# A fused four-layer kernel: statistics of x1 taken in attention, gate and up between the transposes of the quantised MLP, state space tables made inside the long convolution

**Trace summary.** The page is one execution under the profiler, slowest core; times in us unless marked ns, Lnnn a source line. Parts: engine busy times, 40 slices in busy tenths (PEclk is TensorE's granted clock), DMA queues, the critical chain, the costliest instruction groups (busy, mean ns, idle before and its releaser), DMA issues. The chain is left out here.

```text
span 4613.9 us, 92328 instructions
## 1 busy us (share of the span) xinstructions
PE 3890.0 (84%) x30123; PEld 3422.8 (74%) x30123; DVE 3381.8 (73%) x6943; ACT 2270.6 (49%) x3901; POOL 1438.9 (31%) x1190
## 2 busy tenths in 40 slices
PE   2499999999999758888888886777688799879997
PEld 0388888888888558888888885555566699869997
DVE  7677777777777589999999977888455566466665
ACT  2266666666666434433343335767566344334332
POOL 0133333333323112222222220000000254458886
PEclk9899999999999879999999987888799899989998
DMA  1366666666666401111111112333899676533221
GB/s 56 119 178 185 185 184 187 181 186 187 182 186 180 116 26 49 41 48 48 48 42 47 48 37 90 109 109 100 276 322 331 196 224 211 167 99 102 95 95 64
DMA packets 675080, 615.40 MB, mean 133 GB/s; under 512 B 35488, under 2 KB 665504, under 8 KB 666784
## 3 DMA queue, kind: packets, MB, share of 16 engines
q1 hardware_dynamic: 670368, 580.48, 42.6%
q10 hardware_dynamic: 4608, 33.56, 1.8%
HBM read 368.80 MB, written 244.06 MB: 133 GB/s over the span
## 5 line engine op out<-in xcount | busy, mean ns | idle before, releaser
L631 DVE TENSOR_REDUCE at_negmax<-at_ps 128x2 f32<-128x512 f32 x1024 | 705.6, 689 | 370.5 <-PE at_ps L429 367.7
L538 ACT ACTIVATE at_probs<-at_ps 128x512 f32<-128x512 f32 x1024 | 615.9, 602 | 500.9 <-PE at_ps L433 500.5
L429 PE MATMUL at_ps<-at_ks,at_qs 96*128 96x256 f32 x2048 | 590.3, 311 | 14.6 <-DMA at_qs<-at_mT 6.8
L433 PE MATMUL at_ps<-at_qs,at_ks 98*128 98x256 f32 x2048 | 536.6, 284 | 1.3 <-ACT at_probs L538 0.7
L429 PEld LDWEIGHTS at_ps<-at_ks,at_qs 96*128 96x128 f32 x2048 | 389.0, 191 | 125.9 <-DVE at_negmax L631 62.7
L2632 POOL TENSOR_TENSOR tm_g_lo<-tm_ge,tm_g_hi 128x512 fp32r<-128x512 f32 x256 | 422.8, 1686 | 73.2 <-DVE tm_g_hi L2676 73.2
L1011 ACT ACTIVATE fp_sg<-fp_ps 128x352 f32<-128x352 f32 x256 | 119.5, 467 | 615.0 <-PE fp_ps L926 615.0
L433 PEld LDWEIGHTS at_ps<-at_qs,at_ks 98*128 98x128 f32 x2048 | 390.8, 191 | 4.0 <-ACT at_probs L538 3.2
L2609 ACT ACTIVATE tm_ge<-tm_ps,tm_b1c 128x512 f32<-128x512 f32 x256 | 176.9, 691 | 292.2 <-PE tm_ps L2568 292.2
L1057 POOL TENSOR_TENSOR fp_xq<-fp_s,fp_nsc 128x512 f32<-128x512 f32 x64 | 68.0, 1062 | 782.7 <-DVE fp_s L1208 782.7
L926 PE MATMUL fp_ps<-fp_gu_hi,fp_xT_hi 128*128 128x352 f32 x1024 | 280.5, 358 | 7.0 <-DVE fp_hx L1218 5.6
(11 more groups left out here) (316 smaller groups left out, 10668.1 us busy)
## 6 DMA issues: line engine op xcount, KB each, us to landing
rows<-at_qk_hi SPq DMA_DIRECT2D x512, 128.0 KB
at_qs<-rows SPq DMA_DIRECT2D x256, 192.0 KB, 3.7
at_ks<-rows SPq DMA_DIRECT2D x256, 192.0 KB, 4.6
rows<-at_qk_lo SPq DMA_DIRECT2D x256, 128.0 KB
xs<-cv_xo SPq DMA_DIRECT2D x16, 2048.0 KB, 9.3
lc_xg<-xs SPq DMA_DIRECT2D x32, 1024.0 KB, 10.9
lc_toep<-kpad SPq DMA_DIRECT2D x32, 1024.0 KB, 7.5
ys<-lc_yo ACTq DMA_DIRECT2D x32, 1024.0 KB, 8.6
```

The source lines that it names most:

```text
L429: return mm(ps[:, h % 2, q * CHUNK:q * CHUNK + CHUNK], qs[0:ROWS, p, h, q * P:q * P + P], ks[0:ROWS, p, h // 2, :], start=True, stop=True)
L433: return mm(ps[:, 2 + h % 2, t * CHUNK:t * CHUNK + CHUNK], ks[0:ROWS + 2, p, h // 2, t * P:t * P + P], qs[0:ROWS + 2, p, h, :], start=True ...
L538: nc.scalar.activation(probs[:, s % RING].rearrange("p t n -> p (t n)"), ps[:, 2 + s % 2, :], ACT.Exp).then_inc(s_exp, 1)
L631: v.tensor_reduce(negmax[:, h, :], ps[:, h % 2, :].rearrange("p (q k) -> p q k", q=QT), AX.X, ALU.max, negate=True).then_inc(s_max, 1)
```

**Old kernel.**

| | us |
|---|---|
| median of 3 runs | 4806.87 |
| lowest, highest of the 3 | 4613.56, 4811.38 |
| profiled execution, its own time | 4615.65 |
| profiled execution, its span in the trace | 4613.9 |

**Task.**

```python
x = L0_attn_x                                             # (16, 1024, 256) float32
x = x + attention(layernorm(x))                           # 16 heads, chunks of 256 tokens
x = x + fp4_mlp(layernorm(x))
x = x + s4d(layernorm(x))
x = x + ternary_mlp(layernorm(x))

def layernorm(x, eps=1e-5):
    m = mean(x, -1); v = var(x, -1)
    return (x - m) / sqrt(v + eps)

def fp4_mlp(x):                                           # 256 -> 704 -> 256
    gate = fp4_linear(x, w_gate); y = fp4_linear(x, w_up)
    return fp4_linear(silu(gate) * y, w_down)

def fp4_linear(x, w):                                     # both quantised to 8 levels, blocks of 16
    return einsum('bsk,nk->bsn', quant(x), quant(w))

def s4d(u):                                               # 512 channels, 8 modes each
    x, z = split(u @ W_in.T); x = silu(short_conv(x))     # 4 taps
    dtA = exp(log_dt)[:, None] * (-exp(log_A_real) + 1j * A_imag)
    Ct = (C_re + 1j * C_im) * (exp(dtA) - 1) / A
    k = 2 * real(sum_n Ct[:, n] * exp(dtA[:, n] * t))     # kernel over 1024 steps
    y = causal_conv(x, k) + D * x
    return (y * silu(z)) @ W_out.T
```

**Patch.** In attention, VectorE takes mean and variance of each chunk of x1 from the sum that is about to be stored, and keeps them in SBUF (`x1_mv`) for the next phase. The quantised MLP computes all `rstd` and `shift` values once at its start, and has no statistics in its rounds; in TensorE's list the two transposes of h are separated by a gate and up unit, and in VectorE's list `h_made(t + 1, .., 0)` comes first and `down_` comes after `h_low(t - 1, 1)`. The table phase keeps only the per-mode parameters; its loop over 32 groups moves into the long convolution: the tables of group i + 4 are made in step i, B is copied from PSUM into its spread form by ScalarE, C stays in SBUF and is spread by GpSimd, and only the kernel's terms go through DRAM. The loads of x are split into two halves.

```diff
+            def y_statistics(c, b, s):
+                if s == 0:
+                    dve.wait_ge(s_y, c + 1)
+                    for q in range(QT):
+                        last = v.bn_stats(y_stats[:, q], y[:, b, q])
+                    last.then_inc(s_ys, 1)
+                elif s == 1:
+                    dve.wait_ge(s_ys, c * 2 + 1)
+                    v.memset(hold[:], 0.0)
+                    for q in range(QT):
+                        last = v.bn_aggr(y_mv[:, q], y_stats[:, q])
+                    last.then_inc(s_ys, 1)
+                else:
+                    dve.wait_ge(s_ys, c * 2 + 2)
+                    v.tensor_copy(x1_mv[:, bass.ds(c, 1)].rearrange("p o q n -> p (o q) n"), y_mv[:])
...
                     side_piece(k, p, t, s)
+                    if 3 <= s < 6 and exists(k - 5):
+                        y_statistics(k - 5, 1 - p, s - 3)
                     other(k, p, t, s)
...
                 if exists(t - 1):
                     transpose_h(t - 1, 1 - p, 0)
-                    transpose_h(t - 1, 1 - p, 1)
                 if exists(t + 1):
                     gate_up(t + 1, 1 - p, 2)
                 if exists(t - 1):
+                    transpose_h(t - 1, 1 - p, 1)
                     down(t - 1, 0)
...
-            def normed(c, p):
-                act.wait_ge(s_sh, c + 1)
+            def normed(c, p, turn):
+                act.wait_ge(s_sh, 1)
+                act.wait_ge(s_xl[p], turn * 16 + 16)
...
-                                                bias=shift[:, p, t:t + 1], scale=rstd[:, p, t:t + 1])
+                                                bias=shift[:, t, bass.ds(c, 1)], scale=rstd[:, t, bass.ds(c, 1)])
...
+            nc.vector.tensor_scalar(veps[:], x1_mv[:, :, :, 1].rearrange("p c t -> p t c"), LN_EPS, None,
+                                    ALU.add).then_inc(s_mv, 1)
...
             def step(t, p, turn):
+                if exists(t + 1):
+                    h_made(t + 1, 1 - p, 0)
                 if exists(t) or exists(t + AHEAD):
                     scales_of(t, p)
                     units(t, p)
...
                 if exists(t + 1):
-                    h_made(t + 1, 1 - p, 0)
                     h_made(t + 1, 1 - p, 1)
                 if exists(t - 2):
                     residual(t - 2, p, turn - 1)
-                if exists(t + 4):
-                    x_shift(t + 4, p)
                 if exists(t) or exists(t + AHEAD):
                     up(t)
-                    down_(t)
                 if exists(t + 1):
                     h_made(t + 1, 1 - p, 2)
                 if exists(t - 1):
                     h_low(t - 1, 1)
-                if exists(t + 5):
-                    x_stats(t + 5, 1 - p, turn + 2 + p)
-                    x_mean(t + 5, 1 - p)
-                    x_variance(t + 5, 1 - p)
+                if exists(t) or exists(t + AHEAD):
+                    down_(t)
...
-            def step(i, p, turn):
-                sp.wait_ge(s_ct, i + 1)
-                sp.dma_start(ctab[bass.ds(i, 1)].rearrange("o p c t -> p (o c) t"), ct[:, p]).then_inc(s_cst[p], 16)
-                sp.wait_ge(s_bt, i + 1)
-                sp.dma_start(btab[bass.ds(i, 1)].rearrange("o p c t -> p (o c) t"), bt[:, p]).then_inc(s_bst[p], 16)
-                sp.wait_ge(s_ko, i + 1)
-                sp.dma_start(kpad.rearrange("(g h) t -> g h t", h=GH)[bass.ds(i, 1), :, P:].rearrange("o h t -> (o h) t"),
-                             ko[:, p]).then_inc(s_kst[p], 16)
-            steps(sp, step)
...
             def step(i, n, turn, quarter):
                 p = n % 2
                 if exists(i + XB):
                     sp.wait_ge(s_xc, i * 2 + 2)
-                    load_x(i + XB, n)
+                    load_x(i + XB, n, 0)
                 if exists(i + 2):
-                    sp.wait_ge(s_b32, i + 1)
-                    load_b(i + 2, p)
-                    sp.wait_ge(s_c4, i + 1)
-                    load_c(i + 2, p)
+                    sp.wait_ge(s_kst[p], turn * 16 + 32)
+                if exists(i + XB):
+                    load_x(i + XB, n, 1)
+                if exists(i + 2):
                     sp.wait_ge(s_tm, i + 1)
                     load_toeplitz(i + 2, p)
+                if exists(i + 4):
+                    store_kernel(i + 4, p)
...
-                if exists(i + 2):
-                    spread_c(i + 2, n, turn + 1)
+                if exists(i + 5):
+                    sines(i + 5, 1 - p)
                 act.wait_ge(s_ya, i * 2 + 2)
                 act.wait_ge(s_yd, i * 2 + 2)
                 act.dma_start(ys.rearrange("s (g h) t -> g s h t", h=GH)[bass.ds(i, 1)].rearrange("o s h t -> s (o h) t"),
                               yo[:, p]).then_inc(s_st[p], 16)
+                if exists(i + 4):
+                    tables_out(i + 4, p, turn + 2)
...
+            def tables(c, n):
...
+                v.tensor_tensor(g[:, p], sc[:, p], ex[:, bass.ds(c, 1)].to_broadcast([P, 2, P]), ALU.mult).then_inc(s_g, 1)
...
+                v.tensor_scalar(kt[:], gi, at(KI), None, ALU.mult)
+                v.tensor_scalar(ct[:, n % XB, 0], gi, at(NPI), None, ALU.mult)
+                v.tensor_scalar(ct[:, n % XB, 1], gi, at(NPR), None, ALU.mult).then_inc(s_tc, 1)
+                dve.wait_ge(s_tc, c * 2 + 2)
+                v.scalar_tensor_tensor(kc[:, p], gr, at(KR), kt[:], ALU.mult, ALU.add).then_inc(s_kc, 1)
+                v.scalar_tensor_tensor(ct[:, n % XB, 0], gr, at(PR), ct[:, n % XB, 0], ALU.mult, ALU.add)
+                v.scalar_tensor_tensor(ct[:, n % XB, 1], gr, at(NPI), ct[:, n % XB, 1], ALU.mult, ALU.add).then_inc(s_ct, 1)
...
             def step(i, n, turn, quarter):
                 p = n % 2
+                if exists(i + 4):
+                    tables(i + 4, n)
                 dve.wait_ge(s_y, i + 1)
...
                 if exists(i + 2):
                     scan(i + 2, p)
+                if exists(i + 6):
+                    angles(i + 6, p)
```

More of the change, by code:

```diff
@@ L153, in attention_phase @@
         y = sb("y", [P, 2, QT, DIM])
+        y_stats = sb("y_stats", [P, QT, 6])
+        y_mv = sb("y_mv", [P, QT, 2])
         ps = ctx.enter_context(nc.psum_tensor("at_ps", [P, 8, 512], F32))
@@ L743, in fp4_mlp_phase @@
         dn_lo = sb("dn_lo", [P, FT, DIM], F32R)
-        neg_half = sb("neg_half", [P, 2])
+        neg_half = sb("neg_half", [P, TILES])
         xl = sb("xl", [P, 2, 2, DIM])
         xr = sb("xr", [P, 2, 2, DIM])
[L747 to L752, removed]
+        veps = sb("veps", [P, 2, TILES // 2])
+        rstd = sb("rstd", [P, 2, TILES // 2])
+        shift = sb("shift", [P, 2, TILES // 2])
         hx = sb("hx", [P, 2, HX])
@@ L1072, in step @@
                     h_rescaled(t, p)
-                if exists(t + 5):
-                    rstds(t + 5, 1 - p)
+            pool.wait_ge(s_mv, 1)
+            nc.gpsimd.tensor_tensor(rstd[:].rearrange("p t c -> p (t c)"), veps[:].rearrange("p t c -> p (t c)"), neg_half[:],
+                                    ALU.pow).then_inc(s_rstd, 1)
             rounds(pool, step)
@@ L1110, in _ @@
             nc.vector.memset(w_raw[:, 2, KD * FFN:], 0.0).then_inc(s_wz, 1)
+            dve.wait_ge(s_rstd, 1)
+            nc.vector.scalar_tensor_tensor(shift[:], x1_mv[:, :, :, 0].rearrange("p c t -> p t c"), -1.0, rstd[:],
+                                           ALU.mult, ALU.mult).then_inc(s_sh, 1)
             dve.wait_ge(s_w, 96)
@@ L1141, in _ @@
             v = nc.vector
[L1143 to L1165, removed]
             def maxima(t, p):
@@ L1644, in s4_table_phase @@
         s_prms = sem("columns_stored")
[L1645 to L1662, removed]
         block = ctx.enter_context(nc.Block())
@@ L1741, in _ @@
             last.then_inc(s_inT, 1)
-            pe.wait_ge(s_prm, 1)
-            def step(i, p, turn):
-                pe.wait_ge(s_kc, i + 1)
-                if not before(i, 2):
-                    pe.wait_ge(s_bt, i - 1)
-                nc.tensor.matmul(ps[0:GH, 2 * p, 0:P], head_sum[:], kc[:, p], start=True, stop=True)
-                for c in range(2):
-                    last = nc.tensor.transpose(ps[:, 2 * p + 1, c * P:c * P + P], g[:, p, c, :], ident[:])
-                last.then_inc(s_pe, 1)
-            steps(pe, step)
         @block.vector
@@ L1895, in long_conv_phase @@
         prm = sb("prm", [P, COLS, G])
-        one = sb("one", [P, P])
+        ident = sb("ident", [P, P])
+        ramp = sb("ramp", [P, P])
+        head_sum = sb("head_sum", [P, GH])
+        d_col = sb("d_col", [GH, G])
+        ex = sb("ex", [P, G, P])
+        col = sb("col", [P, 2, COLS])
+        cols = sb("cols", [P, 2, COLS])
+        r = sb("r", [P, 2, 2, P])
+        rt = sb("rt", [P, 2, P])
+        sc = sb("sc", [P, 2, 2, P])
+        g = sb("g", [P, 2, 2, P])
+        kt = sb("kt", [P, P])
+        kc = sb("kc", [P, 2, P])
+        ko = sb("ko", [GH, 2, P])
         xg = sb("xg", [P, XB, SEGS, GH])
@@ L1911, in long_conv_phase @@
```

(186 more changed lines are left out.)

108 lines of the change are left out of this document (10 added, 98 removed).

**Forecast.** Limits taken: VectorE busiest in table loop and MLP, TensorE in attention, DMA in the long convolution. From 4615.65 us, -112 - 96 + 10 - 10 + 15 = -193 us gave about 4425 us, range 4370 to 4630 us.

**Effect.** The kernel now needs 5.2% less time.

The changed kernel is faster: the ratio of its time to that of the kernel before is 0.948 (95% interval 0.9463 to 0.9497), about 4374 to 4377 us against 4613 to 4618 us.

A forecast was written before the change was run, and what follows sets the result against it.

The forecast's parts named there:

- The table loop: Table phase at the start: 32 groups at 3.3 us, about 106 us, with the large exponential about 112 us leaving the serial path.
- The MLP: Quantised MLP: without statistics and with gate and up in TensorE's gap, rounds fall from 17.51 to about 16.0 us, 96 us less.
- The statistics: Quantised MLP rounds: statistics and their followers take 1.5 us of VectorE's 16.2 busy; 1.5 us times 64 is 96 us less.
- Attention: Attention phase: it takes over the statistics, but TensorE is the limit there, so 10 us more.
- The long convolution: Long convolution, held by DMA at 10.4 us a group: 10 us less in all, but its start costs 15 us.
- The feared reverse: Long convolution groups take 14 us, 115 us more, MLP gains only 20 us: 4615 us; within 2% was given 0.13.

**Why the prediction was right in direction and size, and wrong in its reasons for the MLP.**

**The sum.** I predicted 4425 us from 4615.65, so 190 us less; it was 240 less, at 4374 us, at the low end of the range of 4370 to 4630 us. Two stages are the main cause of the outcome: the loop over 32 groups of tables that left the start (127.5 us less up to attention, 6.7 us more in the two convolutions: with this part alone the kernel took 4496 us, 118 less), and the order of the work in the quantised MLP (with the two lists reordered and nothing else it took 4514 us, 100 less).

**The table loop: right, its size off.** I took 112 us for it. The step that failed was the count of 11 VectorE instructions a group: there are 12, so the 133 instructions in 40 us are 11.1 groups, 3.6 us each and 115 us in all. The start of the loop, with the product over 128x4096 (4.42 us), its exponential (3.62 us) and two loads of ScalarE tables (1.28 us each), took from 25.94 to 37.12 us, 11 instead of 6. Together 127 us, as measured.

**The MLP: the gain foreseen, its reason mostly wrong.** I said that rounds would go from 17.51 to 16.0 us because the statistics, 1.5 us of VectorE's 16.2, go away, and mentioned TensorE's gap beside it. The step that failed was to take the engine with the higher busy share, VectorE at 93%, for the one that sets the round; the sum had 1.5 us a round for the statistics and nothing for the reordering. The runs showed the reverse: the reordering alone took the mean round from 17.05 to 15.55 us, the statistics then took it to 15.06. That the 96 us expected came as near to the 121 measured as they did is luck, all the more as the 17.51 us were one of the longer rounds.

With the statistics out and both old orders kept, the phase took 1183.5 us, no less than the 1176.7 us with them in: VectorE fell to 86% busy and only waited more. TensorE set the round, by a wait that its own first transpose of h starts: ScalarE copies that half from PSUM (0.80 us), VectorE subtracts (0.96 us), and only then may the second transpose use the banks. TensorE stood 2.05 us there in each round, however idle VectorE was, and waited for nothing else; behind 32 of 46 of these waits the granted clock was at the lower of the two levels, so that a pair of matmuls took 0.79 instead of 0.48 us for some 3 us. Per round, of about 100 matmuls in the trace: before, 2918 matmuls in 500 us are 17.1 us, 15.0 busy and 2.1 idle; after, 3325 are 15.0 us, 14.1 busy and 0.9 idle. So 1.2 us came from less waiting and 0.9 from the clock, together 2.1 us a round.

**Two edits of which each needs the other.** Putting gate and up between the transposes fills TensorE's wait, but only if that unit's banks are free, which VectorE's list decides. In the changed kernel with TensorE's list alone put back, it took 4500 us; with VectorE's alone put back, 4504 us; with both put back, 4501 us; with both new, 4374 us. With TensorE's list old the gap of 2.0 us is back before the second transpose; with VectorE's old there is one of 2.4 us before the gate and up unit instead.

**The statistics: worth 20 us, and only behind the reordering.** Once TensorE no longer sets the round, VectorE does, at 99% busy, and what leaves its list counts. Of the 1.5 us that left, 0.5 us a round came through. Of the 1.0 us that did not, 0.65 went to a new collision: with the statistics gone and the lists new, VectorE's first small operation on the block maxima meets GpSimd's rescaling of h and takes 0.87 us; with the statistics in it took 0.21, and with the statistics gone and the lists old 0.22. With that rescaling shortened by a quarter, it took 0.27 us, and the kernel 4336 to 4342 us. Where the remaining 0.35 us went was not traced.

**The start of the MLP: 8 us more, which the prediction did not have.** All `rstd` values are now one operation of GpSimd, 20.79 us long, and VectorE stands 19.2 us before `shift`, which comes ahead of its work on the weights; that work begins 21.5 instead of 10.8 us into the phase, and the first round's block maxima come 8 us later (64.7 instead of 56.5 us). So the statistics' 20 us are 27 us less in the rounds (991.6 to 964.8 us from the first block maxima to the last), 7.5 more at the start and 1 less at the end. It also explains why the phase took 7 us more with the statistics out and the old orders (1183.5 against 1176.7 us). From these numbers up to some 8 us could be won by taking `shift` behind the weights in VectorE's list; that is an estimate, and no run tried it.

**Attention: 10 us expected, none found.** The phase took 1448.3 us with the statistics and 1445.6 before, but 1449.4 us in a kernel that did not have them and 1445.5 in one that did. That fits the reading of the prediction, that TensorE's list is the limit there (busy nine tenths, VectorE seven); no run tried it further.

**The long convolution: close.** I expected 10 us less in its steady part and 15 more at its start, 5 in all; it is 6.7. From the phase's first load to ScalarE's first copy of a result it took 26.7 us before (3258.05 to 3284.76) and 47.6 after (3011.95 to 3059.51), 21 more. From the first group's result to the last group's it took 315.7 us before and 302.4 after, 13 less (3284.83 to 3600.54, and 3059.52 to 3361.96, by VectorE's first copy of each; in the steady middle 10.1 instead of 10.5 us a group). Both terms were sized too small, the start by 6 and the groups by 3 us. DMA has a share of 1.01 there. But VectorE took 4.3 us more a group where I had expected 3.3, and at 94% it is nearly a second limit; which of the two sets the group now was not tried.

**The feared reverse.** The strongest way to no gain was said to be that the SP queue waits for each group's kernel terms and a group takes 14 us. The queue did come to wait for them (182.9 us in 280), but it waited nearly as long in the kernel before for the Toeplitz products (168.3 us in 280), and DMA was full in both (shares of 0.96 and 1.01).

**What to carry to other kernels.**

The engine with the largest busy share need not set the round. Look for the engine whose single wait comes back in every round at the same place, follow what it waits for into the other engine's list, and move both lists together: one of two coupled reorderings may be worth nothing. Taking work off an engine is worth something only once that engine's list is the limit, and what is then gained can be lost again if its next operations now run beside GpSimd. Work that moves from the rounds to the start of a phase is paid there in full: look at what stands behind it in the list.

**What the runs showed of the hardware.**

**TensorE's clock fell behind waits of 2 us.** With one wait of 2.0 to 2.4 us in each round of 17 us the granted clock of the stage was 0.93 to 0.95 (five kernels); with waits of at most 1.3 us in rounds of 14.5 to 15.6 us it was 1.00 (three kernels). The length of the wait is not all: with waits of 2.05 us the lower level stood behind 32 of 46 (the kernel before), with waits of 2.4 us at another place only behind 23 of 46 (VectorE's list old). No run changed the length of a wait and nothing else.

**VectorE's operations take longer beside GpSimd's.** Groups of the table loop in its own phase before, with GpSimd idle, and then in the long convolution after, where GpSimd spreads C at the same time:

```profile
L1846 DVE TENSOR_SCALAR tb_rt<-tb_r 128x256 f32<-128x256 f32 x11 | 3.2, 294 | 0.4
L1848 DVE TENSOR_TENSOR tb_r<-tb_r,tb_rt 128x256 f32<-128x256 f32 x11 | 4.7, 426 | 0.4
```

```profile
L2081 DVE TENSOR_SCALAR lc_rt<-lc_r 128x256 f32<-128x256 f32 x22 | 14.1, 641 | 0.8
L2083 DVE TENSOR_TENSOR lc_r<-lc_r,lc_rt 128x256 f32<-128x256 f32 x22 | 15.8, 717 | 0.8
```

The same shapes take 641 and 717 ns instead of 294 and 426; a `tensor_scalar` of 128x128 that started 0.2 us before GpSimd took its usual 0.28 us. In the MLP the block maxima, a reduction, ran through the same rescaling at its usual 2.15 us. The Trainium skill, SBUF — State Buffer, section "Who interferes with whom", says that VectorE and GpSimd share one pair of ports; that a `tensor_scalar` can run in a mode that uses both pairs, and then whoever issues first keeps the shared pair for the whole instruction; that an operation with two inputs in SBUF contends with a GpSimd instruction that reads SBUF; and that reductions on this chip never contend. The traces agree: the MLP's `tensor_scalar` ended 0.08 us behind GpSimd's and fell to 0.27 us when GpSimd's work was made shorter.

Not settled: which of the two, DMA or VectorE, now sets the group of the long convolution; and why the rounds of five kernels with different waits and different work of VectorE all have a mean of 17.04 to 17.09 us.
